# Second attention: near bias added by VectorE in PSUM, maxima units dealt evenly and earlier, sums copied out; bias operands made beside the low-rank FFN

### What does this kernel compute?

```python
x = x + L0_attn(xn) + L0_ffn(xn)               # first layer
xn = layernorm(x)
dots = jnp.einsum('bhid,bhjd->bhij', q, k) * SCALE
dist = jnp.clip(seq[None, :] - seq[:, None], -10, 10) + 10
attn = jax.nn.softmax(dots + conv[:, dist][None], axis=-1)
out  = jnp.einsum('bhij,bhjd->bhid', attn, v)  # -> (b, n, 256)
H    = gelu((xn @ U1) @ V1 + b1)
x    = x + out @ W_out + b_out + (H @ U2) @ V2 + b2
```

### What was edited?

VectorE adds the near bias: to the scores in PSUM by a tensor_tensor on the band's columns ahead of ScalarE's exponential, to the units that hold the diagonal by two tensor_tensor_reduce with a bias 896 wide, to the units beside it on nine columns. The units run 40 ahead of their step's first scores, two to each key tile. ScalarE copies the column sums out of PSUM, and VectorE takes their reciprocal in four pieces. The bias operands are made within the FFN's stage; X goes to DRAM there, lends its SBUF to the wide bias, and is read again by the output projection, which stores chunk by chunk. The core of the diff:

```diff
+        def near(s, J):
+            lo, hi = max(J * P - BAND - (s % 4) * CHUNK, 0), min(J * P + P + BAND - (s % 4) * CHUNK, CHUNK)
+            return (lo, hi) if lo < hi else None
...
-            if s + 1 == NSTEP:
-                return []
-            first = lambda j: min(NU, 2 * j + j // 2)
-            return list(range(first(J), first(J + 1)))
+            first = s * NU + 2 * J + 2 * LAG + NU
+            return [(u // NU, u % NU) for u in (first, first + 1) if u < NSTEP * NU]
+        def spill(s, k):
+            t, ch = k // NCH % 4, k % NCH
+            return 0 if t == 0 and ch == s % 4 - 1 else 1 if t == 3 and ch == s % 4 + 1 else None
+        LAST_UNIT = NT - LAG - 1
...
+            skewed = lambda at, length, n: bass.AP(tensor=EXT.tensor, offset=EXT.offset + at + P - 1,
+                                                   ap=[[NH * (LK + LQ) - 1, P], [length, NH], [1, n]])
+            sp.dma_start(bq, skewed(NH * LK, LQ, WIDE)).then_inc(bias_loaded, 16)
+            sp.dma_start(bk[:], skewed(0, LK, BW)).then_inc(bias_loaded, 16)
...
+                if s > 1:
+                    act.wait_ge(max_done, (s - 1) * NU)
+                act.activation(qs[:, s % 2, 0], qg[:, s % NQ], ACT.Copy).then_inc(q_high, 1)
...
+            def copy_sums(s):
+                act.wait_ge(sums_ready, s + 1)
+                if s > 0:
+                    act.wait_ge(turned, s * 4)
+                act.activation(sums_sb[:], max_ps[:, 0, :], ACT.Copy).then_inc(sums_copied, 1)
...
+                    if J == SUMS_AT and s > 0:
+                        copy_sums(s - 1)
+                    if s % 4 == 2 and s // 4 + 1 < NB * NG:
+                        if J == 5:
+                            k_parts(s // 4 + 1, 0)
+                        if J == NT - 2:
+                            k_parts(s // 4 + 1, 1)
+                    if J == LAST_UNIT - 2 and s + 2 < NSTEP:
+                        q_parts(s + 2)
+                    if J == LAST_UNIT + 1 and s + 1 < NSTEP:
                         maxima_rows(s + 1)
-                    if J == NT - 2 and s % 4 == 2 and s + 2 < NSTEP:
-                        k_parts(s // 4 + 1, 0)
-                        k_parts(s // 4 + 1, 1)
-                    if J == NT - 1 and s + 2 < NSTEP:
-                        q_parts(s + 2)
+            copy_sums(NSTEP - 1)
...
-            def band(out, tile, p, lo, hi, off, cols):
-                for half in range(2):
-                    for odd in range(2):
-                        rows = ROWS[odd]
-                        one = (c.ident, crossed)[half != odd]
-                        m = pe.matmul(out(odd)[:, cols], one[rows, :], tile[rows, p, half, lo - off:hi - off], start=False, stop=(half == 1))
-                return m
             def max_unit(s, k):
-                q4, g, w = s % 4, group(s), s // 4
+                w = s // 4
                 p, t, ch = k // (4 * NCH), k // NCH % 4, k % NCH
-                i0 = (4 * q4 + t) * P
-                near = [x for x in pieces(i0 - BAND, i0 + P + BAND, 0, T) if x[0] // CHUNK == ch]
                 keys = slice(ch * CHUNK, (ch + 1) * CHUNK)
                 queries = slice(t * P, (t + 1) * P)
                 if k == 0:
-                    pe.wait_ge(q_high, s + 1)
                     pe.wait_ge(q_mid, s + 1)
-                    if s > 0:
-                        pe.wait_ge(nm_copied, s)
-                if q4 == 0 and k % (4 * NCH) == 0:
+                if s % 4 == 0 and k % (4 * NCH) == 0:
                     pe.wait_ge(k_mid, w * NP + p + 1)
                 if s * NU + k > 0:
                     pe.wait_ge(max_done, s * NU + k)
-                if s > 1 and k == units(s - 1, SUMS_AT)[-1] + 1:
-                    pe.wait_ge(sums_read, s - 1)
-                last = [(1, 0)] + ([(-1, -1)] if ch == q4 else [])
-                for qp, kp in [(0, 0), (0, 1)] + last:
+                if k == 0 and s > 1:
+                    pe.wait_ge(nm_copied, s)
+                if k == 2 * (LAG + SUMS_AT) + 1 and s > 1:
+                    pe.wait_ge(sums_copied, s - 1)
+                for qp, kp in ((0, 0), (0, 1), (1, 0)):
                     for odd in range(2):
                         rows = ROWS[odd]
-                        if qp < 0:
-                            m = pe.matmul(max_ps[:, odd, :], kx[rows, 2 * g + p, 6 + t, :], hot[rows, :], start=False, stop=not near)
-                        else:
-                            m = pe.matmul(max_ps[:, odd, :], qs[rows, qp, p, queries], ks[rows, kp, p, keys], start=(qp == 0 and kp == 0),
-                                          stop=(not near and (qp, kp) == last[-1]))
-                for lo, hi in near:
-                    m = band(lambda odd: max_ps[:, odd, :], bq, 2 * g + p, lo, hi, i0 - BAND, slice(lo - ch * CHUNK, hi - ch * CHUNK))
+                        m = pe.matmul(max_ps[:, odd, :], qs[rows, s % 2, qp, p, queries], ks[rows, kp, p, keys],
+                                      start=(qp == 0 and kp == 0), stop=(qp == 1))
                 m.then_inc(max_ready, 1)
...
-                    m = pe.matmul(t_ps[:, 2 * p + odd, :], kx[rows, 2 * g + p, variant, :], qx[rows, s % 2, p, :], start=False, stop=not near)
-                for lo, hi in near:
-                    m = band(lambda odd: t_ps[:, 2 * p + odd, :], bk, 2 * g + p, lo, hi, off, slice(lo - q0, hi - q0))
+                    m = pe.matmul(t_ps[:, 2 * p + odd, :], kx[rows, 2 * g + p, variant, :], qx[rows, s % 2, p, :], start=False, stop=True)
...
+            pe.wait_ge(nm_copied, 1)
+            for k in range(2 * LAG):
+                max_unit(1, k)
...
-                        if len(more) > 2:
-                            max_unit(s + 1, more.pop(0))
+                        for u in late:
+                            max_unit(*u)
+                        late = []
                         scores(*following, 1)
-                        if more:
-                            max_unit(s + 1, more.pop(0))
+                    if more:
+                        max_unit(*more[0])
                     product(s, J)
-                    for k in more:
-                        max_unit(s + 1, k)
                     if J == SUMS_AT and s > 0:
                         sums(s - 1)
-                    if J == NT - 3 and s + 1 < NSTEP:
+                        late = more[1:]
+                    elif len(more) > 1:
+                        max_unit(*more[1])
+                    if J == LAST_UNIT and s + 1 < NSTEP:
                         turn_maxima(s + 1)
...
+            def band(s, J, p):
+                lo, hi = near(s, J)
+                h, off = group(s) * GH + 2 * p, J * P - BAND - (s % 4) * CHUNK
+                dve.wait_ge(t_ready, (s * NT + J) * 2 + p + 1)
+                dve.tensor_tensor(t_ps[:, 2 * p:2 * p + 2, lo:hi], t_ps[:, 2 * p:2 * p + 2, lo:hi], bk[:, h:h + 2, lo - off:hi - off],
+                                  ALU.add).then_inc(banded, 1)
+            steps_before = lambda s, k: sum(spill(r, j) is not None for r in range(s) for j in range(NU)) + sum(spill(s, j) is not None for j in range(k))
             def max_unit(s, k):
                 p, t, ch = k // (4 * NCH), k // NCH % 4, k % NCH
+                h = group(s) * GH + 2 * p
                 dve.wait_ge(max_ready, s * NU + k + 1)
+                if ch == s % 4:
+                    for odd in range(2):
+                        m = dve.tensor_tensor_reduce(trash[:, odd, :], max_ps[:, odd, :], bq[:, h + odd, 384 - t * P:384 - t * P + CHUNK],
+                                                     1.0, -BIG, ALU.add, ALU.max, accum_out=part_max[:, p, odd, t, ch:ch + 1])
+                    m.then_inc(max_done, 1)
+                    return
+                side = spill(s, k)
+                if side is not None:
+                    cols = (slice(CHUNK - BAND, CHUNK), slice(0, BAND))[side]
+                    dve.tensor_tensor(max_ps[:, :, cols], max_ps[:, :, cols], corr[:, side, h:h + 2, :], ALU.add).then_inc(max_steps, 1)
+                    dve.wait_ge(max_steps, steps_before(s, k) + 1)
                 dve.tensor_reduce(part_max[:, p, :, t, ch], max_ps[:], AX.X, ALU.max).then_inc(max_done, 1)
...
+            def turn_over(s, piece):
+                cols = slice(piece * P, (piece + 1) * P)
+                dve.wait_ge(sums_copied, s + 1)
                 if s > 0:
                     dve.wait_ge(y_done, s)
-                dve.reciprocal(recip[:], max_ps[:, 0, :]).then_inc(sums_read, 1)
-                dve.wait_ge(sums_read, s + 1)
+                dve.reciprocal(recip[:, cols], sums_sb[:, cols]).then_inc(turned, 1)
+            def outputs(s):
+                dve.wait_ge(turned, s * 4 + 4)
...
+            for k in range(2 * LAG):
+                max_unit(1, k)
...
+                    more = units(s, J)
+                    following = (s, J + 1) if J + 1 < NT else (s + 1, 0)
+                    for p in range(NP):
```

(229 more changed lines are left out.)

174 lines of the change are left out of this document (71 added, 103 removed).

### Where does the old version spend its time?

The page is one execution under the profiler, slowest core; times in us unless marked ns, Lnnn a source line. Parts: engine busy times, 40 slices in busy tenths (PEclk is TensorE's granted clock), DMA queues, the critical chain, the costliest instruction groups (busy, mean ns, idle before and its releaser), DMA issues. The chain is left out here.

```text
span 5927.2 us, 68658 instructions
## 1 busy us (share of the span) xinstructions
PE 4250.1 (72%) x23621; PEld 1970.4 (33%) x23621; DVE 3226.7 (54%) x6686; ACT 2252.5 (38%) x2943; POOL 2126.9 (36%) x1076
## 2 busy tenths in 40 slices
PE   4326776747677277778577686769588988888896
PEld 2213464525556121112111123322233433333333
DVE  4314696736969366677467683210355555555541
ACT  1014444453544144647254464214133333333332
POOL 0021111201011333436244354010166666666676
PEclk9666798867989567878577798779599999999998
DMA  4621211302021323320331311330200000000001
GB/s 172 228 108 39 75 55 66 121 32 82 19 97 61 127 73 87 84 69 10 97 97 39 95 30 36 144 114 15 64 6 10 30 10 8 31 8 10 8 3 63
DMA packets 224013, 373.71 MB, mean 63 GB/s; under 512 B 35648, under 2 KB 165452, under 8 KB 212684
## 3 DMA queue, kind: packets, MB, share of 16 engines
q1 hardware_dynamic: 197068, 239.34, 13.4%
q0 software_dynamic: 24128, 129.62, 6.0%
q10 hardware_dynamic: 2496, 0.59, 0.0%
HBM read 233.10 MB, written 135.80 MB: 62 GB/s over the span
## 5 line engine op out<-in xcount | busy, mean ns | idle before, releaser
L1787 POOL TENSOR_TENSOR a_total<-a_total,a_probs 128x2048 f32<-128x2048 f32 x224 | 1014.0, 4527 | 452.9 <-ACT a_probs L1829 449.7
L1979 DVE TENSOR_REDUCE a_part_max<-a_max_ps 128x2 f32<-128x1024 f32 x512 | 627.8, 1226 | 685.9 <-PE a_max_ps L1874 363.2
L1079 POOL TENSOR_TENSOR a_probs<-a_probs,a_FFT 128x1024 f32<-128x1024 f32 (+1 forms) x320 | 653.8, 2044 | 933.6 <-ACT a_probs L1144 932.9
L1829 ACT ACTIVATE a_probs<-a_t_ps 128x1024 f32<-128x1024 f32 x512 | 521.2, 1023 | 990.5 <-PE a_t_ps L1899 582.8
L1278 DVE CUSTOM_DVE_ANT_0 a_trash<-a_max_ps,a_FF 128x512 f32<-128x512 f32 (+3 forms) x1280 | 733.2, 607 | 209.3 <-PE a_max_ps L1183 179.1
L1183 PE MATMUL a_max_ps<-a_kg,a_qg 96*128 96x512 bf16 (+3 forms) x1280 | 523.7, 448 | 295.3 <-DVE a_part_max L1278 178.6
L814 PE MATMUL e_count_ps<-s_FFT,ident_bf 128*128 128x256 bf16 (+1 forms) x2976 | 429.8, 296 | 231.2 <-DVE s_FFT L883 231.2
L1874 PE MATMUL a_max_ps<-a_ks,a_qs 64*128 64x512 bf16 x3072 | 439.0, 393 | 171.5 <-DVE a_part_max L1979 133.2
L1894 PE MATMUL a_t_ps<-a_qg,a_kg 64*128 64x512 f32 x2048 | 547.0, 612 | 14.1 <-ACT a_probs L1829 14.1
L1163 ACT ACTIVATE a_probs<-a_probs 128x2048 f32<-128x2048 f32 (+1 forms) x320 | 528.0, 1651 | 26.8 <-ACT a_nmT L1136 22.7
L1204 PE MATMUL a_t_ps<-a_qg,a_kg 99*128 99x512 bf16 (+3 forms) x1280 | 413.1, 425 | 116.0 <-DMA a_qg<-a_nmT 103.1
(11 more groups left out here) (289 smaller groups left out, 6011.9 us busy)
## 6 DMA issues: line engine op xcount, KB each, us to landing
a_qg<-QS SPq DMA_DIRECT2D x32, 384.0 KB, 9.6
a_kg<-KS SPq DMA_DIRECT2D x8, 1536.0 KB, 9.5
a_vg<-V SPq DMA_DIRECT2D x12, 1024.0 KB, 14.0
a_kg<-KS SPq DMA_DIRECT2D x8, 1152.0 KB, 10.8
XT<-l_ln_xt SPq DMA_DIRECT2D x16, 512.0 KB, 2.6
p_xt<-XT POOLq DMA_DIRECT2D x16, 512.0 KB, 4.1
V<-p_v SPq DMA_DIRECT2D x8, 1024.0 KB, 6.4
QA<-p_full SPq DMA_DIRECT2D x32, 256.0 KB, 3.9
```

The lines of the kernel that those rows point to most:

```text
L1079: pool.tensor_tensor(out, out, FFT[:, J:J + 1, c0:CHUNK].broadcast_to([P, 2, CHUNK - c0]), ALU.subtract).then_inc(t_added[1], 1)
L1787: pool.tensor_tensor(total[:, s % 2], before, probs[:, n % 3], ALU.add).then_inc(added, 1)
L1829: act.activation(probs[:, n % 3, hs, :], t_ps[:, hs, :], ACT.Exp).then_inc(exp_done, 1)
L1979: dve.tensor_reduce(part_max[:, p, :, t, ch], max_ps[:], AX.X, ALU.max).then_inc(max_done, 1)
```

### What were the times without the change?

| what | before |
|---|---|
| median of 3 runs | 5915.47 us (5913.05 to 5937.4) |
| profiled execution | 5928.8 us, span 5927.2 us |
| TensorE busy in the span | 4250.1 us (72%) |
| VectorE busy / GpSimd busy in the span | 3226.7 us (54%) / 2126.9 us (36%) |
| attention, 4420 to 5840 us: PE / DVE / ACT / POOL busy | 1271.58 / 710.78 / 498.78 / 979.41 us of 1420 |
| granted TensorE clock there | 0.99 |
| GpSimd's add of exponentials | 240 adds, 4.53 us each |
| reduction of a maxima unit | 512, 1.23 us each |
| TensorE turning the maxima: waits for VectorE | 38.1 + 23.8 us in 16 steps |
| output projection: VectorE idle until GpSimd's bias add | 25.03 us |

### What happened to the run time?

Change in run time: -2.5%.

The kernel takes 5777.15 us (median of 4 runs, 5759.31 to 5785.29), before 5921.68 us in the same comparison: ratio 0.9749, 95% interval 0.9717 to 0.9781, so 144.5 us faster, 63 us less than the 207 us forecast.

A forecast was written before the change was run, and what follows sets the result against it. TensorE was taken to set the pace, GpSimd's add next. Savings of 165 us in the loop, 42 in the bias stage and 20 in the projection, less 20 lost in the prologue, made 207 us: 5708 us, range 5645 to 5785.

The forecast's parts named there:

- two intervals of the old kernel: Second attention, TensorE: 7.16 us per key tile near the diagonal, 4.94 away, both with two maxima units; difference the bias bands.
- the price of a loop step: Second attention's loop: a step falls from 100 us to 89 us, saving 165 us over fifteen steps.
- 79 us of matmuls: Loop step on TensorE: 16 key tiles at 4.94 us each, without bands and with two units per tile.
- 2 for the sums: Loop step: 2 us added for the sums.
- 4 for the turning of the maxima: Loop step: about 4 us added for the turning of the maxima.
- a stretched subtraction: VectorE's query remainder, 1.22 us in prologue, 4.6 on average, presumably stretched by GpSimd, delays TensorE 3 to 4 us a step.
- The way to slower: Loop: four reciprocals stretched 3.5 us each, band adds too; step 105 us, kernel about 5950 us; slower given 0.02.
- 42 us saved by the bias stage: Bias stage, 3906 to 3948 us, goes; its work fits into the FFN's idle VectorE and GpSimd.
- 20 by the projection: Output projection: loses VectorE's 25 us wait for GpSimd's bias add, overlaps its store, reloads X; 20 us saved.
- 20 lost in the prologue: Ahead of the loop: wider bias load before the first maxima and eight units more cost 20 us.

### Why was the prediction right in direction and 63 us too high in its gain?

**The main cause of the gain** is the attention's loop, 100.4 of 144.5 us over fifteen of its 16 steps, and there the near bias leaving TensorE together with the new order of sums and maxima units (the row maxima of 128 queries by 512 keys). With TensorE's bias matmuls simply left out of the old kernel the loop fell from 1504.8 to 1432.7 us (72.0). In the new kernel with VectorE's near bias left out it was 1357.7 us: the new order is worth another 75.0. Most of this is the even dealing, by an estimate from the intervals of the old kernel without bands: six of 6.44 us with three units, six of 4.94 with two, one of 4.29 and three of 3.35 without units make 82.6 us a step, sixteen of 4.94 make 79.0, so 54 us in fifteen steps. No run changed the dealing alone. Putting the near bias on VectorE gives 46.7 of these 147 us back.

**A reading that was wrong, without harm to the sum:** the forecast took two intervals of the old kernel, 7.16 us near the diagonal and 4.94 us away from it, as both holding two maxima units, and their difference as the bands. The longer one holds three units. With the bands left out three units still took 6.44 us, so the bands made 0.72 of the 2.22 us, and the third unit 1.50. The sum went by the 4.94 us alone, and with two units to every tile all but two to four tiles of a step did come to 4.94 to 5.16 us.

**The step that failed** is the price of a loop step: 89 us forecast, 93.6 measured (92.8 counted from product to product). It was built as 79 us of matmuls, 2 for the sums, 4 for the turning of the maxima and 3 to 4 for a stretched subtraction, with nothing for VectorE's new adds. The 79 us stand. The rest was mis-sized:
- The sums cost 4.1 us a step over a plain tile (9.04 us on average against 4.94), not 2, because ScalarE's copy stands ahead of the next exponentials. With the copy one tile later the tile took 6.6 us and the kernel 5747.77 us.
- Turning the maxima with the subtraction for the query remainder ahead of it costs 8.5 us (13.4 against 4.94), not 7 to 8. With the turning behind the next scores the kernel took 5734.43 us. (The waits of the turning in the table of the kernel before, 38.1 + 23.8 us, are those of the weight loads and of the matmuls, which pass at the same time; the matmuls alone waited 23.8 us in 16 steps, and 69.1 us in the kernel after.)
- Remainders of the keys, subtractions on VectorE, stand ahead of a band add (VectorE's add of the near bias to the scores) once in four steps and cost 6.5 us there, 1.3 us a step; the forecast did not count them.
- The near tiles' own adds make up the rest, about 0.7 us a step.

By cause instead of by place, the largest miss is the near bias on VectorE, put at nothing: with it left out a step took 90.5 us, 3.1 less. About 9 of its 46.7 us are spread over the near tiles; 30 are at the two tiles where band adds queue behind long operations of VectorE. With copy and turning both moved, and all the adds kept, the kernel took 5699.22 us, close to the 5708 forecast: the missing time was in waits of TensorE's order, not in matmuls.

**What makes VectorE late there** was guessed rightly, and the run with GpSimd's adds halved shows it: the mean of the subtraction for the query remainder went from 2.85 to 1.22 us, that of the far add (the far bias added to the maxima of the units) from 0.99 to 0.30, and the loop from 1404.4 to 1347.9 us. The gain came at the two tiles of a step where such operations stand ahead of TensorE's work, 46.0 us at the turning and 9.3 at the remainders of the keys. Two far adds that began at 4988.76 us ended at 4991.86, GpSimd's add at 4991.71. By the Trainium skill, page "SBUF — State Buffer", section "Who interferes with whom", a VectorE instruction with two SBUF inputs contends with a GpSimd instruction that reads SBUF, and one with at most one SBUF input, outside the two-port modes, does not. The traces agree: the subtraction and the far add have two SBUF inputs, and the reciprocals, with one, took 0.94 us with full and with halved adds.

**The way to slower did not come about**: it needed the four reciprocals stretched by 3.5 us each and the band adds too. The reciprocals took 0.94 us, and the band adds 0.44 to 0.47 us at full width.

**TensorE's clock** made the waits dearer. Behind a wait of 1.62 us at the sums and one of 3.42 us at the turning, the granted clock stood at 0.50 (1.2 GHz) for two microseconds, and four score matmuls took 2.08 us instead of 1.02. How much of the missing time is the clock alone was not measured.

**Outside the loop** the forecast was 42 us saved by the bias stage, 20 by the projection, and 20 lost in the prologue, and counted by its own terms each nearly held. From the first load of the bias stage (before, 3906.00 us) or of the FFN (after, 3910.46) to the FFN's last output it was 241.3 and 202.7 us, 38.6 saved; the stages ahead, which are the same, ended 4.5 us later in this trace. From there to the first product, with the wider bias load and the eight units more, 21.0 us were lost. From the last step's first product to the end, over that step and the projection, 20.6 were saved. So the loop holds nearly all of the missing time: it saved 109.8 us by this count, not 165, which is 55 of the 63 us. The projection now makes its first add 14 us after VectorE's last work of the attention, not 25, but it goes on at 3.45 us a chunk with TensorE as the releaser, and its end is that chain.

### What carries over to other kernels?

Taking work off the engine that sets the pace pays only as far as its program order lets it run on: look for the two or three points in a step where it waits for a chain through other engines, and put that engine's own matmuls in front of them. Work given to an "idle" VectorE is not free when it queues behind operations with two SBUF inputs while GpSimd streams from SBUF; count such operations at their stretched length, and keep them away from the adds that release the exponentials. ScalarE's order counts likewise: a copy that waits for something late should stand behind the exponentials that are already due.

### What was not expected of the hardware?

A copy of 1008 elements that took 0.69 us in the old bias stage took 17.02 us beside the FFN: it began 1 us after GpSimd's add to X, and ended 0.5 us after it (timelines of VectorE and GpSimd, kernel after).

```profile
3918.94 17.02 DVE L2155 COPY b_ext<-b_cb 128x1008 f32<-128x1008 f32 x1 [12.37 <-DMA b_cb<-in_L_attn_conv_dram]
```

```profile
3917.97 17.45 POOL L2094 TENSOR_TENSOR X<-X,f_b 128x8192 f32<-128x8192 f32 x1
```

It delayed nothing: the FFN's first output came at 3960.58 us. The Trainium skill, page "SBUF — State Buffer", section "Who interferes with whom", names copies among the operations that can enter a two-port mode and are then blocked for the whole of the other engine's instruction, if that one was first. The trace agrees, by the two starts and the two ends. It works the other way as well: a GpSimd add that began at 4323.49 us, while VectorE's subtraction for the query remainder ran from 4321.47 to 4324.15, took 5.01 us where others took 4.51.
